# A mixture-of-experts block on one core: casts two units, low parts three and down projections five units behind the gate

### What does this kernel compute?

```python
x = _layernorm(x + attention(x))                 # channel attention, gelu projection
scores = sigmoid(x @ gate_w.T) + gate_bias       # then the best 4 of 8 groups, the best 6 of 64
h = silu(einsum('th,eih->eti', x, eg_w)) * einsum('th,eih->eti', x, eu_w)
routed = einsum('eti,ehi,te->th', h, ed_w, comb) # comb: weights of the picked experts, else 0
x = _layernorm(x + shared + routed)
```

### Which lines change?

In step s the cast is now that of unit s-2 (before s-1), the low part that of s-3 (before s-2) and the down projection that of s-5 (before s-4). The copy of `y_ps` that ends a batch moves from step 3 to step 4 of the next. The sizes of the rings stay: six slots of `hid` and `hid_hi`, three of `hid_lo` and of the Silu.

```diff
-    LAG = 4
+    LAG = 5
     S = 3
     R = 6
     SPARE = (0, 18)
-    LO_LAG = 2
+    HI_LAG, LO_LAG = 2, 3
...
-            split_x=(0, AHEAD), take_weights=(1, AMID), take_y=(3, BEHIND),
+            split_x=(0, AHEAD), take_weights=(1, AMID), take_y=(4, BEHIND),
...
-                    if step >= 1:
-                        hidden_hi(b, side, step - 1)
+                    if step >= HI_LAG:
+                        hidden_hi(b, side, step - HI_LAG)
                     elif not first:
-                        hidden_hi(b - 1, 1 - side, NS - 1)
+                        hidden_hi(b - 1, 1 - side, NS + step - HI_LAG)
...
-            hidden_hi(NB - 1, 1, NS - 1)
+            for step in range(NS - HI_LAG, NS):
+                hidden_hi(NB - 1, 1, step)
```

### What did one profiled run look like?

One profiled execution on the slowest core, in us unless ns is written; L12 is line 12 of the kernel. 1 busy time (PEld: TensorE's weight loads), 2 busy tenths in 40 slices (PEclk: granted clock), 3 DMA queues, 4 the chain that ended last, 5 costly groups with the idle time before them and its releaser, 6 DMA issues.

```text
span 757.9 us, 11307 instructions
## 1 busy us (share of the span) xinstructions
PE 682.6 (90%) x3049; PEld 543.6 (72%) x3049; DVE 640.6 (85%) x1253; ACT 428.6 (57%) x867; POOL 455.8 (60%) x287
## 2 busy tenths in 40 slices
PE   7668989998998989978998989979899889999995
PEld 6546777876876777856777767857778668778883
DVE  6897998889978998869988898868988899786675
ACT  4235457654775457544665547645576647656653
POOL 4544576756665575736665567635666566757773
PEclk9898999999999999989999999989999999999998
DMA  5320000000000000000001000100000000000000
GB/s 203 115 88 1 1 12 3 2 1 1 1 28 2 0 1 1 29 2 0 1 0 29 0 0 0 28 2 0 1 0 28 0 0 0 0 16 0 1 9 20
DMA packets 7156, 11.88 MB, mean 16 GB/s; under 512 B 576, under 2 KB 4672, under 8 KB 7104
## 3 DMA queue, kind: packets, MB, share of 16 engines
q1 hardware_dynamic: 6816, 11.04, 4.4%
q10 hardware_dynamic: 288, 0.30, 0.2%
HBM read 9.25 MB, written 2.10 MB: 15 GB/s over the span
## 4 chain that ended last, share of the span: by engine, by line
PE 27%; issue 26%; POOL 26%; DVE 14%; ACT 4%; DVEq 1%; DMA 1%; POOLq 0%; ACTq 0%; SPq 0%
POOL work L804 25%; PE y_ps L330 3%; PE y_ps L332 3%; PE y_ps L331 3%; PE gate_ps L330 2%; PE gate_ps L331 2%; PE up_ps L332 2%; PE gate_ps L332 2%; PE up_ps L331 2%; PE up_ps L330 2%; DVE hid_lo L900 2%; DVE work L885 2%; DVE tmp L945 1%; POOL kn L807 1%; DVE tmp L947 1%
## 5 line engine op out<-in xcount | busy, mean ns | idle before, releaser
L804 POOL TENSOR_TENSOR work<-work,comb 128x512 f32<-128x512 f32 x255 | 410.7, 1618 | 254.4 <-DVE work L885 250.4
L596 ACT CAST hid_hi<-work 128x512 fp32r<-128x512 f32 x264 | 164.2, 622 | 199.4 <-POOL work L804 195.4
L900 DVE TENSOR_TENSOR hid_lo<-work,hid_hi 128x512 fp32r<-128x512 f32 x264 | 242.8, 920 | 0.0
L885 DVE TENSOR_TENSOR work<-work,up_ps 128x512 f32<-128x512 f32 x248 | 169.4, 683 | 71.0 <-ACT work L586 62.1
L586 ACT ACTIVATE work<-gate_ps 128x512 f32<-128x512 f32 x248 | 147.9, 596 | 49.3 <-PE gate_ps L332 48.8
L330 PE MATMUL y_ps<-hid_hi,moe_hi 128*128 128x512 f32 x264 | 108.3, 410 | 17.1 <-ACT hid_hi L596 17.1
L332 PE MATMUL y_ps<-hid_hi,moe_lo 128*128 128x512 f32 x264 | 104.7, 396 | 0.0
L331 PE MATMUL y_ps<-hid_lo,moe_hi 128*128 128x512 f32 x264 | 103.2, 391 | 0.0
L330 PE MATMUL gate_ps<-xn_hi,moe_hi 128*128 128x512 f32 x248 | 98.6, 398 | 0.0
L332 PE MATMUL gate_ps<-xn_hi,moe_lo 128*128 128x512 f32 x248 | 98.3, 396 | 0.0
L332 PE MATMUL up_ps<-xn_hi,moe_lo 128*128 128x512 f32 x248 | 98.1, 395 | 0.0
(11 more groups left out here) (179 smaller groups left out, 906.0 us busy)
## 6 DMA issues: line engine op xcount, KB each, us to landing
work<-moe_w_in SPq DMA_DIRECT2D x9, 704.0 KB, 4.3
xt<-x_t_in SPq DMA_DIRECT2D x8, 256.0 KB, 2.7
out<-z_out SPq DMA_DIRECT2D x8, 256.0 KB, 2.3
shared<-proj_in SPq DMA_DIRECT2D x1, 352.0 KB, 3.0
row<-rows_in ACTq DMA_DIRECT2D x1, 288.0 KB, 6.0
col<-cols_in ACTq DMA_DIRECT2D x1, 7.0 KB, 3.2
```

Source lines behind the costliest of these rows:

```text
L596: act.copy(hid_hi[k][:, :], hid[k]).then_inc(s_hhi, 1)
L804: pool.tensor_tensor(hid[k], hid[k], comb[:, :], ALU.mult).then_inc(s_scaled, 1)
L885: dve.tensor_tensor(hid[slot(side, step)], silu[step % S], banks(side, step)[1][:, :], ALU.mult).then_inc(s_prod, 1)
L900: dve.tensor_tensor(hid_lo[step % S][:, :], hid[k], hid_hi[k][:, :], ALU.subtract)\
```

### How fast was the old version?

| | |
|---|---|
| time, median of 3 | 761.19 us (761.16 to 761.57) |
| the profiled execution, its own time | 759.67 us |
| its span | 757.9 us |
| mean granted TensorE clock | 0.974 |
| TensorE matmul busy | 682.6 us (90%) |
| VectorE busy | 640.6 us (85%) |
| ScalarE busy | 428.6 us (57%) |
| GpSimd busy | 455.8 us (60%) |

### What happened to the run time?

Run time went down by 2.5%.

| | before | after |
|---|---|---|
| time, median of 4 | 761.34 us (761.16 to 761.57) | 742.09 us (741.35 to 743.44) |
| ratio, 95% interval | | 0.9749 (0.9732 to 0.9766) |
| the profiled execution, its own time | 759.67 us | 743.44 us |
| its span | 757.9 us | 741.7 us |
| TensorE, VectorE busy | 682.6, 640.6 us | 678.5, 644.4 us |

The change takes 19 us off, 2.5%. The two profiled executions differ by 16.2 us, and what follows accounts for those 16.2; the profile after is that of the slowest of its four executions.

A forecast was written before the change was run, and what follows sets the result against it. No single engine was taken to bound the kernel throughout, though TensorE is close to full between 60 and 740 us. The sum was 761.2 - 5 - 3 + 1.5, about 755 us, with a range of 747 to 765.

The forecast's parts named there:

- the cast's wait passes through Silu to the product: On ScalarE and VectorE: earlier Silu and centring copies save about 3 us over seven batches, estimated from VectorE's 66.5 us wait.
- TensorE's wait for the down projection falls by 10 us and half of it comes back: On TensorE: of 15.2 us waiting for the cast about 10 go, VectorE being full brings half back; 5 us counted.
- The 1.5 us for longer ends: At batch ends and in the first batch: an extra down, an extra low part and less gap filling cost about 1.5 us.
- The other side: VectorE paces, TensorE gains nothing, low parts meet GpSimd's scaling more: 0.02 us on each of 264 units, 768 us; slower 0.24.

### Why was the prediction wrong?

The prediction was 755 us with 747 to 765 as its range; 742.09 us was measured. The direction was right, the size was not.

**The main cause of the 19 us.** ScalarE runs its instructions in order, and in the kernel before the cast to the high part stood at a place where the scaling on GpSimd was not done. It waited 191.9 us in all, with Silu, centring copies and normalisations ready behind it. Casting a unit later brings that wait to 12.3 us. With the cast alone put back the kernel took 759.47 us where before took 759.41, and the wait was 190.9 us again: without the cast's move nothing is gained. But the cast's move needs the other two. With the cast alone moved the kernel took 754.95 us; VectorE then waited 13.9 us for late casts and its low parts took 264.8 us instead of 251.7. With the low part alone put back, in longer rings for it, the kernel took 760.0 us, against 744.38 with these rings and all three stages moved. With the down projection alone put back it took 789.98 us. So the gain is that of a shift of the whole chain cast, low part, down by one unit with its inner distances kept: one unit from cast to low part, two from low part to down.

**The step that failed: the cast's wait passes through Silu to the product, priced at 3 us.** The prediction had the path from one example in the trace, and it was right: VectorE's wait for the Silu fell from 66.5 to 24.0 us. Its price, 3 us together with the centring copies, is the term of the sum that was mis-sized. TensorE's late starts for the centring and normalising items alone fell by 4.2 us. The larger part stands behind them and is nowhere in the prediction: TensorE stands still at the end of every batch for the routing weights of the next, and its late starts there fell from 11.3 to 4.9 us over seven batches, 6.4 us. Two things made the weights come sooner. On VectorE the routing begins with the scores. The product ahead of them waits 0.3 us for its Silu and not 1.7, so the scores start 0.5 us sooner after the router; and GpSimd's scaling of that product is all but done by then, so the scores take 0.5 us instead of 1.5. The wait for the routing weights, 13.5 us, stood in the same profile; what VectorE had waited for ahead of that routing was not asked.

**The step that TensorE's wait for the down projection falls by 10 us and half of it comes back.** Five us were expected, and the late starts ahead of down projections fell by 3.7 us. That the sizes are near is luck, for the first half of the step rests on a misread row. The profile puts this wait down to the cast, and the prediction took it so. But the cast had ended some 2 us or more before each of these matmuls, and each started 0.15 us after the end of its low part on VectorE. The cast held none of them back, so there were no 10 us for its move to free; there were 23 such waits and there are 16. The second half, that VectorE is full there and holds TensorE back, is what the traces show: in that stretch TensorE still idles 1.8 of 10 us, against 2.0 before. Nor is that wait the heart of the gain: with the low part put back next to the cast and the down projection left late, it fell to 0.2 us and the kernel took 760.0 us.

**The 1.5 us for longer ends.** They did not show. Up to the first transposition of the routing weights the profiled execution was 1.0 us shorter, and from the last one to the last transposition of the end 0.6 us shorter (72.2 to 71.7 us). Whether that part of the start moves from run to run was not measured; among the runs here it lies between 69.8 and 71.3 us.

**The other side**, slower by more low parts that meet GpSimd's scaling: low parts of over 0.8 us did become more frequent, 96 of 264 against 79, and the group grew from 242.8 to 251.7 us, 0.034 us a unit where 0.02 had been allowed. That it did not make the kernel slower is no proof that it cost nothing; what is seen is that VectorE's idle time fell by 20 us all the same. Two readings of rows in the prediction are off without weight in its sum: the 0.69 us of a low part is the row of a product (a low part does take 0.68 to 0.69 us with GpSimd idle), and the windows shown reach from 350 to 360 us, not from 345 to 370; in the profile VectorE is busy 4.8 to 5.0 of each 5 us from 345 to 370, and TensorE idles 1.0 of each 5 us from 350 to 365.

The account above is of the 16.2 us between two profiled executions. The remaining 3 us of the difference of the medians lie in the spread of the executions and are not located; the profiled execution after had a mean granted clock of 0.975, the other three 0.977 to 0.981.

### What carries over to other kernels?

On an engine that runs in order, the price of a wait is not read at the instruction that waits but at those that stand ready behind it, and then at what the engines they feed do next; follow that line as far as the next place where the busiest engine stands still. Where a wait is for several things, check the end of each against the start of what waited: the name in the row may be that of one long done. When one stage of a pipeline over several engines is moved back, check each distance behind it: a stage that is left right behind the moved one inherits the wait, here at a cost of up to the whole gain. And where a wait vanishes from the busiest engine and the time stays, look at the second busiest engine: the wait will have moved to the next thing that hangs on it.

### What did the runs show of the hardware?

A low part on VectorE takes 0.68 to 0.69 us when GpSimd does not run and up to 1.80 us when a scaling begins with it. In the changed kernel's timeline:

```profile
256.60 1.29 POOL L805 TENSOR_TENSOR work<-work,comb 128x512 f32<-128x512 f32 x1 [1.76 <-DVE work L886]
256.63 1.80 DVE L901 TENSOR_TENSOR hid_lo<-work,hid_hi 128x512 fp32r<-128x512 f32 x1
```

Both read two operands from SBUF. The Trainium skill, page "Perfetto Trace Analysis", section "Optimizing Scalar/DVE Operations", says that GpSimd and VectorE share a read port of SBUF, so that work moved from one to the other may not help. The traces agree as far as they go: 1.12 us more for the low part beside a scaling. The scores, which also read two operands from SBUF, took 0.43 us with no scaling beside them and 1.52 with one for 1.24 us of that. Both end only some tenths of a microsecond after the scaling (0.54 us the low part shown, 0.28 the scores), as if they made little headway until it was done. Products, which read one operand from SBUF and one from PSUM, took 0.67 to 0.69 us in all of the kernel before, also in the 81 of 264 that a scaling overlapped for over 0.4 us. What was not expected is how much this depends on order alone: with the same work, the group of low parts took from 237.4 us (the down projection put back) to 268.0 us (the low part put back), 13%.

In the trace a wait of TensorE shorter than 0.16 us between two matmuls of 512 columns leaves no mark, since the record is 0.39 us long and the next starts after 0.23. The same page, section "Tensor Engine Instruction (MATMUL, LD_WEIGHTS)", says that the end of a matmul's record is an estimate. The item of the normalised rows, 1.7 to 0.8 us, was found by the starts alone.
